# Routing a third batch to its experts inside attention, with sparse tiles in the last FFN and one dense batch instead of two

## What was changed

WAVE, the number of batches that are routed, goes from 2 to 3, so JT goes from 8 to 12, NT from 23 to 31 and the dense steps from 16 to 8. Batch 2's tail, gate, routing and scatter, and the tile table, are placed in groups 12 to 14 of attention; the places of all pieces are now stated in tables by group and unit. The last FFN begins with eleven tiles (3, 2, 3, 3), with the tail of batch 3 between them; then the first four dense steps have five tiles each beside them, and the last four have none. SyncE reads the table's row numbers four with one load. Several scratch buffers move to other places, and three batches, not two, get their expert rows added at the end from DRAM.

```diff
@@ -119,11 +119,24 @@
 ROW_W = D + 2
 UNUSED = 4096
 IN_RING, Y_RING = 8, 4
+READ = 4
 DENSE = (B - WAVE) * E
-TWO_TILES = 11
-GATE_AT, GATE_PARTS = 4, 6
-ROUTE_AT, TABLE_AT = 11, (15, 18, 20)
-SUM_AT = {14: 0, 15: 1}
+TILES_AHEAD = (3, 2, 3, 3)
+TILES_BESIDE = (5, 5, 5, 5, 0, 0, 0, 0)
+SUM_AT = {6: 0, 7: 1}
+GATE_PARTS = 6
+TAILS = {(4, 16): (0, 0), (5, 16): (0, 1), (6, 16): (0, 2), (7, 16): (0, 3),
+         (8, 16): (1, 0), (9, 16): (1, 1), (10, 16): (1, 2), (11, 16): (1, 3),
+         (12, 16): (2, 0), (12, 18): (2, 1), (13, 7): (2, 2), (13, 16): (2, 3)}
+NORMS = {(6, 6): 0, (10, 6): 1, (13, 5): 2}
+EXPS = {(7, 18): 0, (11, 18): 1, (13, 18): 2}
+GATES = {(7, 19): (0, 0), (7, 21): (0, 1), (8, 1): (0, 2), (8, 3): (0, 3), (8, 5): (0, 4), (8, 6): (0, 5),
+         (11, 19): (1, 0), (11, 21): (1, 1), (12, 1): (1, 2), (12, 3): (1, 3), (12, 5): (1, 4), (12, 6): (1, 5),
+         (13, 19): (2, 0), (13, 21): (2, 1), (14, 1): (2, 2), (14, 3): (2, 3), (14, 5): (2, 4), (14, 6): (2, 5)}
+ROUTES = {(8, 7): 0, (12, 7): 1, (14, 6): 2}
+SLOTS_AT = {(8, 8): 0, (12, 8): 1, (14, 7): 2}
+TABLE_STEPS = {(14, 11): 0, (14, 14): 1, (14, 17): 2}
+SCATTERS = {9: (0, range(0, 4)), 10: (0, range(4, 8)), 13: (1, range(0, 8)), 14: (2, range(0, 8))}
 SEL_GROUP, SEL_AT, POS_AT = 5, 7, 11
 
 
...
@@ -146,21 +164,17 @@
     return uses
 
 
-def tail_in(g):
-
-    return (g % GROUPS,) if g >= GROUPS else ()
-
-
-def routed(g):
-
-    return g // GROUPS - 2 if g % GROUPS == 0 and g // GROUPS - 2 in range(WAVE) else None
-
-
-def tile_steps(m):
-
-    first = 2 * min(m, TWO_TILES) + max(m - TWO_TILES, 0)
-    count = 2 if m < TWO_TILES else 1
-    return [i for i in range(first, first + count) if i < NT]
+def tiles_ahead(k):
+
+    first = sum(TILES_AHEAD[:k])
+    return range(first, first + TILES_AHEAD[k])
+
+
+def tiles_beside(m, half):
+
+    first = sum(TILES_AHEAD) + sum(TILES_BESIDE[:m])
+    middle, last = first + (TILES_BESIDE[m] + 1) // 2, first + TILES_BESIDE[m]
+    return range(first, middle) if half == 0 else range(middle, last)
 
 
 def slot_count(slot):
...
@@ -282,17 +296,18 @@
         GW, GK, GS = (small[:, n * T * E:(n + 1) * T * E].rearrange("p (t e) -> p t e", t=T) for n in range(3))
         NTE, FIRST, LAST, COUNT = (small[:, P + n * E:P + (n + 1) * E] for n in range(4))
         TE, TS = (small[:, 2 * P + n * NT:2 * P + (n + 1) * NT] for n in range(2))
-        QKV_A, QKV_B = (QKV[:, n * JT:(n + 1) * JT, :].rearrange("p n c -> p (n c)") for n in range(2))
+        QKV_A, QKV_B = (QKV[:, lo:hi, :].rearrange("p n c -> p (n c)") for lo, hi in ((0, JT), (JT, B * T)))
         XROW = QKV_A[:, 0:2 * JT * ROW_W].rearrange("p (k j c) -> p k j c", k=2, j=JT)
         QKV_A = QKV_A[:, 2 * JT * ROW_W:]
         YST = [QKV_A[:, n * D:(n + 1) * D] for n in range(Y_RING)]
         XTS = [QKV_A[:, (Y_RING + n) * P:(Y_RING + n + 1) * P] for n in range(2)]
+        TR = [QKV_A[:, (Y_RING + 2) * P + n * HID:(Y_RING + 2) * P + (n + 1) * HID] for n in range(2)]
         XT_IN = [QKV_B[:, n * ROW_W:(n + 1) * ROW_W] for n in range(IN_RING)]
-        QKV_B = QKV_B[:, IN_RING * ROW_W:]
-        TR = [QKV_B[:, n * HID:(n + 1) * HID] for n in range(2)]
-        TH = [QKV_B[:, (2 + n) * HID:(3 + n) * HID] for n in range(2)]
+        OH_FREE = [oh[:].rearrange("p h t q -> p (h t q)").bitcast(F32) for oh in OH]
+        TH = [OH_FREE[0][:, n * HID:(n + 1) * HID] for n in range(2)]
         WST = [*KZ_LATER[0], *KZ_LATER[1]]
-        YB = [[r[:, :].rearrange("p (t d) -> p t d", t=T) for r in pair] for pair in ((QS, VS), (PR, HXT))]
+        YB = [[r.rearrange("p (t d) -> p t d", t=T) for r in pair]
+              for pair in ((QS[:, :], VS[:, :]), (PR[:, :], HXT[:, :]), (OH_FREE[1][:, 0:L], OH_FREE[1][:, L:2 * L]))]
         XS = nc.dram_tensor("xs", [SLOTS, ROW_W], F32)
         YT = nc.dram_tensor("yt", [2 * JT * P, D], F32)
 
...
@@ -415,7 +430,10 @@
             sp.wait_ge(S["p2_done"], (NG - 2) * UNITS)
             for n in range(NT):
                 slot = n % IN_RING
-                row = sp.value_load(TABLE[0:1, n:n + 1], min_val=0, max_val=E * JT)
+                if n % READ == 0:
+                    _, read = nc.values_load_multi_w_load_instructions(
+                        TABLE[0:1, n:min(n + READ, NT)], engines=[mybir.EngineType.SP], min_val=0, max_val=E * JT)
+                row = read[n % READ]
                 if n == HG:
 
                     sp.wait_ge(S["p2_done"], (NG - 1) * UNITS)
...
@@ -431,8 +449,6 @@
 
                 sp.dma_start(out[:, seq(b), :], X[:, seq(b), :]).then_inc(S["stored"], 16)
 
-            sp.wait_ge(F[1]["acc"], E)
-            store(WAVE)
             sp.wait_ge(S["p2_done"], NG * UNITS)
             for slot in range(Y_RING):
                 sp.wait_ge(Y_OUT[slot], 16 * slot_count(slot))
...
@@ -598,30 +614,30 @@
             for g in range(NG):
                 b = g // GROUPS
-                if g % GROUPS == 2 and b:
-                    rstd("t", b - 1)
-                    if b + 1 < B:
-                        with_bias(b + 1, 4).then_inc(S["t_xb"], 1)
+                for a in range(WAVE):
+                    if (g, a) in ((6, 0), (10, 1), (13, 2)):
+                        rstd("t", a)
+                if g % GROUPS == 2 and b and b + 1 < B:
+                    with_bias(b + 1, 4).then_inc(S["t_xb"], 1)
+                if g in (SEL_GROUP, NG - GROUPS):
+                    attended(g - 1)
                 if g == SEL_GROUP:
-                    attended(g - 1)
                     pool.wait_ge(S["misc_free"], free("pos") + 1)
                 if g + 3 < NG:
                     onehot(g + 3)
-                if g and g != SEL_GROUP:
+                if g and g not in (SEL_GROUP, NG - GROUPS):
                     attended(g - 1)
                 if g % GROUPS == 0 and 2 <= b + 1 < B:
                     stacks(b + 1)
                 if g % GROUPS == 1 and 2 <= b + 1 < B:
                     values(b + 1)
-                for a in range(WAVE):
-                    lo = T * (g - GROUPS * a - 2 * GROUPS - 2 + a)
-                    if 0 <= lo < 2 * T:
-                        for n in range(lo, lo + T):
-                            scatter(a, n)
+                if g in SCATTERS:
+                    for n in SCATTERS[g][1]:
+                        scatter(SCATTERS[g][0], n)
             attended(NG - 1)
             for n in range(NT):
                 tile_out(n)
-                if n == 5:
+                if n == tiles_ahead(1)[-1]:
                     rstd("t", B - 1)
 
 
...
@@ -879,19 +893,20 @@
                 nc.scalar.activation(HID_T[n % 2][1][:, :], RELU[u % 4][:, :], ACT.Square).then_inc(s["square_act"], 1)
 
             tile_copy(0)
+            for k in range(4):
+                for i in tiles_ahead(k):
+                    tile_step(i)
+                if k in (0, 2):
+                    tail(B - 1, k)
             hidden(0)
+            t_exp(B - 1)
             for m in range(DENSE):
-                steps = tile_steps(m)
-                for i in steps[0:1]:
+                for i in tiles_beside(m, 0):
                     tile_step(i)
                 if m + 1 < DENSE:
                     hidden(m + 1)
-                if m in (1, 4):
-                    tail(B - 1, 0 if m == 1 else 2)
-                for i in steps[1:]:
+                for i in tiles_beside(m, 1):
                     tile_step(i)
-                if m == 5:
-                    t_exp(B - 1)
 
 
         @block.vector
...
@@ -1268,66 +1285,72 @@
             maxima(range(UNITS_Q, UNITS_Q + LEAD))
             gathered_kv(1)
             for g in range(NG):
-                b = g // GROUPS - 1
                 for u in range(UNITS):
                     maxima(scored_beside(g, u))
                     if (g, u) in MORE_ROUNDS:
                         rounds(1, 1)
                         if taken[1] == 2 * ROUNDS:
                             mask(1)
-                    if (g, u) == (SEL_GROUP, 2):
+                    if (g, u) == (SEL_GROUP + 1, 1):
                         row_numbers()
-                    if routed(g) is not None and u == ROUTE_AT + 1:
-                        slots(routed(g))
-                    if routed(g) == WAVE - 1 and u in TABLE_AT:
-                        table(TABLE_AT.index(u))
+                    if (g, u) in SLOTS_AT:
+                        slots(SLOTS_AT[g, u])
+                    if (g, u) in TABLE_STEPS:
+                        table(TABLE_STEPS[g, u])
                     if (g, u) == (SEL_GROUP, SEL_AT + 1):
                         dve.wait_ge(S["misc_full"], full("sel"))
                         marks(MISC).then_inc(S["misc_free"], 1)
                     if (g, u) == (SEL_GROUP, POS_AT + 1):
                         dve.wait_ge(S["misc_full"], full("pos"))
                         places(1, MISC).then_inc(S["misc_free"], 1)
-                    if GATE_AT <= u < GATE_AT + GATE_PARTS and g % GROUPS == 0 and b >= 1:
```

(134 more changed lines are left out.)

## The computation

```python
x = x + attn_a(layernorm(x))      # Haar wavelets, 16 heads
x = x + ffn(layernorm(x))
x = x + attn_b(layernorm(x))      # local band, top 128 keys, 64 global keys, 16 heads
x = x + ffn(layernorm(x))

def ffn(x, Wg, W1, W2):           # E = 8 experts, TOP_K = 2, hidden 256
    probs = softmax(x @ Wg)
    top_w, top_i = top_k(probs, 2)
    top_w = top_w / (sum(top_w) + 1e-8)
    combine = sum(one_hot(top_i) * top_w)       # a weight per row and expert, two of eight not zero
    h = square(relu(einsum('td,edh->teh', x, W1)))
    y = einsum('teh,ehd->ted', h, W2)
    return einsum('te,ted->td', combine, y)
```

## Baseline

| | before |
|---|---|
| time, median of 3 runs | 598.68 us (598.3 to 599.05) |
| the profiled execution's own time | 602.45 us |
| its span | 600.4 us |
| PE busy | 537.8 us (90%) |
| VectorE (DVE) busy | 410.6 us (68%) |
| ScalarE (ACT) busy | 359.1 us (60%) |
| GpSimd (POOL) busy | 256.0 us (43%) |
| chain that ended last | PE 63%, DVE 23%, issue 7%, ACT 3%, POOL 3% |

### Its profile

The page is one execution under the profiler, slowest core; times in us unless marked ns, Lnnn a source line. Parts: engine busy times, 40 slices in busy tenths (PEclk is TensorE's granted clock), DMA queues, the critical chain, the costliest instruction groups (busy, mean ns, idle before and its releaser), DMA issues.

```text
span 600.4 us, 13594 instructions
## 1 busy us (share of the span) xinstructions
PE 537.8 (90%) x4653; PEld 337.5 (56%) x4653; DVE 410.6 (68%) x1462; ACT 359.1 (60%) x782; POOL 256.0 (43%) x413
## 2 busy tenths in 40 slices
PE   5899999999876898999989997998878899999995
PEld 2477777676554454554445544554444444687874
DVE  2536658489998799999778678686677842343433
ACT  6466765667321366667655775667536575766762
POOL 1402001332307995445259866488720430242320
PEclk9999999999895799999999998999979999999998
DMA  7920000000000000000000000000000005243203
GB/s 230 310 64 2 1 1 1 2 1 11 0 2 8 9 14 14 12 15 11 6 14 12 14 8 9 13 14 26 26 13 9 27 19 177 81 133 126 73 29 103
DMA packets 28165, 24.57 MB, mean 41 GB/s; under 512 B 6705, under 2 KB 24501, under 8 KB 28097
## 3 DMA queue, kind: packets, MB, share of 16 engines
q1 hardware_dynamic: 26848, 21.59, 12.3%
q0 software_dynamic: 1248, 2.12, 1.1%
HBM read 7.29 MB, written 7.95 MB: 25 GB/s over the span
## 4 chain that ended last, share of the span: by engine, by line
PE 63%; DVE 23%; issue 7%; ACT 3%; POOL 3%; another core or an unknown queue 0%; DVEq 0%; ACTq 0%; POOLq 0%
PE BANK L1496 7%; PE BANK L1514 7%; PE BANK L1613 5%; PE BANK L1764 4%; PE BANK L1564 4%; PE BANK L1784 4%; PE BANK L1588 4%; DVE QST L1183 4%; PE BANK L1585 3%; PE BANK L1619 3%; DVE SW L1137 3%; PE BANK L1616 2%; DVE M L1135 2%; DVE QST L1186 2%; DVE X L1119 2%
## 5 line engine op out<-in xcount | busy, mean ns | idle before, releaser
L786 ACT ACTIVATE PT<-BANK 128x256 f32<-128x256 f32 (+2 forms) x352 | 158.4, 494 | 110.2 <-PE BANK L1588 84.1
L518 POOL TENSOR_SCALAR OH<-IOTA,POS 128x128 bf16<-128x128 bf16 x240 | 140.3, 606 | 2.2 <-DVE POS L1151 1.0
L1178 DVE CUSTOM_DVE_ANT_0 XN_a<-BANK,BANDQ 128x256 f32<-128x256 f32 (+1 forms) x128 | 62.5, 489 | 27.6 <-PE BANK L1564 24.9
L1514 PEld LDWEIGHTS BANK<-W,PT 128*128 128x128 f32 x512 | 62.5, 193 | 15.7 <-issue 14.9
L1178 DVE CUSTOM_DVE_ANT_0 XN_c<-BANK,BANDQ 128x384 f32<-128x384 f32 (+1 forms) x128 | 62.4, 488 | 11.9 <-PE BANK L1564 10.9
L1585 PE MATMUL BANK<-BANDK,IDB 128*128 128x128 bf16 x384 | 64.5, 223 | 1.7 <-ACT PT L786 0.8
L1514 PE MATMUL BANK<-W,PT 128*128 128x128 f32 x512 | 62.7, 276 | 0.0
L1496 PE MATMUL BANK<-XNT_ALL,W 128*128 128x512 f32 x128 | 62.1, 610 | 0.0
L525 POOL TENSOR_TENSOR SUM<-NRM 128x128 f32<-128x128 f32 x16 | 7.3, 459 | 124.2 <-DVE NRM L1199 124.2
L1585 PEld LDWEIGHTS BANK<-BANDK,IDB 128*128 128x128 bf16 x384 | 34.1, 99 | 41.9 <-ACT PT L786 21.8
L697 ACT ACTIVATE PT<-BANK 128x512 f32<-128x512 f32 x64 | 38.1, 598 | 32.2 <-PE BANK L1496 31.7
(11 more groups left out here) (296 smaller groups left out, 1168.7 us busy)
## 6 DMA issues: line engine op xcount, KB each, us to landing
xs<-W SPq DMA_DIRECT2D x1, 4225.0 KB, 19.3
KZB<-W SPq DMA_DIRECT2D x12, 256.0 KB
KZC<-W SPq DMA_DIRECT2D x11, 256.0 KB
W<-w SPq DMA_DIRECT2D x2, 1024.0 KB, 8.8
QKV<-xs SPq DMA_DIRECT2D x23, 65.0 KB
X<-x SPq DMA_DIRECT2D x4, 256.0 KB, 3.6
out<-X SPq DMA_DIRECT2D x4, 256.0 KB
KZB<-KALL SPq DMA_DIRECT2D x20, 36.0 KB, 1.9
```

Source lines behind the costliest of these rows:

```text
L518: last = nc.gpsimd.tensor_scalar(OH[g % 2][:, i, t, :], IOTA[:, :], POS[:, t, c:c + 1], None, ALU.is_equal)
L786: nc.scalar.activation(PT[u % PT_RING][:, 0:w], P2_BANK[u % SCORE_RING][:, 0:w], ACT.Exp, scale=SCALE).then_inc(S["exp_done"], 1)
L1178: nc.vector.tensor_tensor_reduce(out=JUNK[v % 2][:, 0:n], in0=P1_BANK[v % SCORE_RING][:, 0:n], in1=BANDQ[:, off:off + n], scale=1.0, scala ...
L1514: last = mm(DOWN_BANK[n % 2][:, t * P:(t + 1) * P], HID_T[n % 2][hh][:, t * P:(t + 1) * P], W2[:, e, hh, :], start=(hh == 0), stop=(hh == ...
```

## On the chip

The kernel now needs 2.8% less time.

The changed kernel takes 581.37 us (median, 580.72 to 583.2), beside 598.67 us (598.3 to 599.05) before: the ratio is 0.9716, with a 95% interval of 0.9693 to 0.9739, so 17.3 us less. The forecast was 14 us less and 584.5 us.

The account below looks back on a forecast made before the run. PE was taken to set the time in the last stage, from 507 us on. Terms of -20 + 3 + 1 + 2 gave -14 us, so 584.5 us was predicted, within 577 to 593 us.

Parts of the forecast that it names:

- -20 us of PE work in the last FFN: Last FFN: eight dense steps go (28.1 us), eight worst-case tiles come (8.1 us), so PE is relieved of 20.0 us.
- +3 for eleven tiles that run alone: Last FFN's tiles without dense steps: ScalarE paces them at 1.2 us each, batch 3's norm and gating less covered; 3 us lost.
- +1 for the steps with five tiles: Last FFN's four dense steps with five tiles: PE needs 8.6 us each, ScalarE little less; another 1 us lost.
- +2 for batch 2's routing in attention: Attention: batch 2's row numbers, gate and table cost 1.7 us of PE and partly hidden VectorE work; 2 us on the path.
- The step that failed first: Attention: only batch 2's added pieces were priced, at 2 us; moving the gates and routing of batches 0 and 1 got no term.
- what arrives of the 20 us of PE work: Last FFN: not all 20.0 us arrives; 3 us lost on lone tiles and batch 3's tail, 1 us on five-tile steps.
- The danger that was named: Last FFN: tile loads, started later, land only every 2.4 us; 31 tiles need 74 us, about 601 us total; slower: 0.04.
- The read of four row numbers with one load: Last FFN's tile loads: SyncE's single table read for four tiles helps it issue fast enough; no separate size given.

## Review

### Why the time came out near the forecast, with the gain in other places

The prediction gave -20 us of PE work in the last FFN, +3 for eleven tiles that run alone, +1 for the steps with five tiles and +2 for batch 2's routing in attention, together -14; measured are -17.3. The range held the time. Two of its steps did not hold, and their errors partly cancelled: what it priced is worth 8.2 us and not 14, and 9.4 us came from a place that it had not priced. That the time came out near 584.5 us is luck to that extent.

**The main causes of the outcome are two, of nearly equal size.** The new places of the gates and the routing of batches 0 and 1 inside attention are worth 9.4 us: put alone into the kernel before, they took it from 599.04 to 589.6 us, and taken back alone from the changed kernel they cost 9.3 (581.37 to 590.63). The rest of the change, sparse tiles for batch 2 in the last FFN and its routing in attention, is worth 8.2 us (589.6 to 581.37; the medians of the kernel before that were taken beside these two differ by 0.4 us).

**The step that failed first: the old batches' pieces were taken as moved, not as repaired.** The prediction priced only what batch 2 adds to attention. In the kernel before, whose attention passes through groups of 22 units, the six gate parts of a batch stood in six consecutive units, 4 to 9, and the routing matmuls at unit 11, one unit behind the division of unit 10. DVE came late to the division and PE, which takes its products in order, stood there. In the timeline of the kernel before that was one row of 26 routing matmuls at 444.42 us; the prediction took its 0.83 us of length as a price and passed over the 2.21 us of wait for DVE's division that the same row has in its bracket. The mask that these matmuls read was not late; in the program they also wait until the division has freed the buffer that they write. Ahead of the division DVE had its last gate parts, which they do not read, and maxima to do (timeline of the kernel before: the mask, the last maxima, the division, the routing):

```profile
439.83 0.18 DVE L948 TENSOR_SCALAR MSK<-GR 128x32 bf16<-128x32 f32 x1
...
442.56 0.76 DVE L1186 TENSOR_REDUCE QST<-BANK 128x4 f16<-128x256 f32 x2
443.23 0.45 DVE L1198 RECIPROCAL RD<-BANK 128x48 f32<-128x48 f32 x1
443.71 0.56 DVE L1199 TENSOR_TENSOR NRM<-BANK,RD 128x384 f32<-128x384 f32 x1
...
444.42 0.83 PE L1430 MATMUL BANK<-MSK,TRI 128*128 128x8 bf16 x26 [2.21 <-DVE NRM L1199]
```

The stretches of the kernel before around it (length; busy us of PE, PEld, DVE, ACT, POOL; clock, DMA share, GB/s) show the rest:

```profile
437.00:441.00 4.00, 3.31 (x42) 1.99 (x40) 3.76 (x15) 2.08 (x6) 0.98 (x2) 1.00 0.15 39
441.00:445.00 4.00, 1.17 (x28) 0.83 (x27) 3.64 (x12) 0.49 (x1) 0.56 (x2) 0.77 0.00 0
445.00:450.00 5.00, 5.00 (x77) 3.51 (x75) 2.31 (x8) 1.03 (x3) 0.35 (x1) 0.50 0.02 3
```

DVE is full (3.64 of 4 us) while PE does 1.17 of 4. Then it is the other way round: PE runs with a granted clock of 0.50, that is at 1.2 GHz, after it had stood, and DVE has only 2.31 of 5 us to do. What one engine loses in the wait, the other loses in part behind it. In the changed kernel the whole of group 12 keeps the full clock and is 4.7 us shorter; the first row is before, the second after:

```profile
432.88:458.44 25.56, 20.36 (x231) 11.46 (x231) 20.43 (x80) 12.25 (x30) 6.01 (x11) 0.87 0.04 9
```

```profile
427.22:448.08 20.86, 18.80 (x231) 10.91 (x230) 17.89 (x71) 12.41 (x29) 10.55 (x20) 1.00 0.05 11
```

DVE has 2.5 us less to do in the second, as the tile table and some gate parts moved to other groups; but with the table gone and only the gates and routing at the old units, group 12 still took 25.5 us, so the table's move is not the cause. Both halves of the placement count: with the routing alone back behind the division the changed kernel took 3.9 us more (585.26), with the gates back as well another 5.4. And it is not the routing's wait alone: with the gates at the old units and the routing three units later the kernel took 592.3 us, as the wait went to other products that DVE had to release. The page "PSUM — Partial Sum Buffer" of the Trainium skill, section "Engine vs sequencer instructions", says that VectorE's queue is strictly first in, first out and that matmuls start in program order; the trace agrees, as DVE's division started at 443.23 us, behind the gate parts, and PE, which went on without a pause behind the routing, idled for 2.21 us ahead of it.

The loss does not need the lower clock. With the gates and the routing alone back at the old places, group 8 took 22.77 us at the full clock (the first row), beside 19.03 in the changed kernel (the second), so 3.7 us of loss at the full clock; in the kernel before the same group took 22.98 us at a mean clock of 0.93:

```profile
353.42:376.19 22.77, 17.74 (x208) 9.54 (x207) 18.75 (x67) 14.20 (x34) 12.56 (x22) 1.00 0.04 10
```

```profile
354.36:373.39 19.03, 17.29 (x207) 9.57 (x206) 16.50 (x64) 14.25 (x33) 10.36 (x18) 1.00 0.05 11
```

For group 12 the share of the clock is not separated: it took 25.56 us at 0.87 before, and 25.51 at 0.93 with the old places alone put back.

**The step that was mis-sized: what arrives of the 20 us of PE work.** The prediction let eight dense steps (28.1 us) go and eight tiles (8.1 us) come, and put the loss in the last FFN at 4 us. The removed and added products cost what was said: dense products kept 1.72 and 1.79 us, and a tile alone 1.01. But the last FFN shrank by 10.5 us of the span, so 9.5 were lost and not 4. The four steps with five tiles take 10.1, 9.6, 9.6 and 9.6 us instead of 8.6, so 4.6 us more, where +1 was put in for all. In the first of them DVE also does gate parts of batch 3, and a down product waits 0.40 us for DVE. The opening takes 22.6 us for eleven tiles (11.1 us of PE) and the first parts of batch 3's tail, where 1.2 us a tile and small change had been put in; in undisturbed tiles of that stretch the pace is 1.28 us, as PEld, which brings each product's stationary operand into TensorE, waits 0.21 to 0.25 us for ScalarE's Square ahead of each down product; in four places an up product waits for ScalarE's copy, 2.7 us in all. In the kernel before PE's waits in the last FFN were 3.7 us. By difference (an estimate, 9.5 less 4.6) the opening and the rest of the stage lost 4.9 us, where 3 had been put in. ScalarE is not full in the steps with five tiles, busy for 6.75 of the 9.62 us between 546.46 and 556.08; that its Square and copy set the pace is read from the waits, and no run took them away.

Two possible causes of the long opening were tried, and neither sets it. Without table reads the time stayed (581.2 us) and the opening lost 1.0 us; without batch 3's layer norm the time stayed (581.4) and the opening lost 1.0; without both the opening lost 2.3 us and the median fell by 2.4, to 578.93, with overlapping intervals. About 20 us remain against 13.3 of products (eleven tiles, a transpose of the last group's output, and two transposes and the output projection of the tail: 0.44, 0.45, 0.89 and 0.45). At 1.28 us a tile these products make 16.3. With neither norm nor reads, the only waits of PE left in the opening end with ScalarE: 2.7 us of PE for its copy and 2.3 us of PEld for its Square. That its pace and its two copies in the tail (PE idle 0.84 us after each) make the rest is read from the traces.

**The step that held: batch 2 in attention costs about 2 us.** Beside the kernel before with the new places of the old batches, group 14, with batch 2's gates, routing and scatters, went from 14.28 to 16.2 us, group 6 grew by 0.8 and group 15 shrank by 0.5; with 0.2 us each in groups 12 and 13 that makes 2.6 us.

**The danger that was named came only in part.** The prediction saw a slower kernel if the tiles' loads, started later, landed only every 2.4 us. (Its sum for that case, 74 + 14 + 6 + 2 us on top of the 507 us at which it lets the stage begin, gives 603 us and not the stated 601.) The loads did start later: 2.1 us ahead of attention's last products (492.85 us, beside 494.99), where the kernel before had 10.4. But they were not that slow. Loads held PE for 1.5 us in all of the last FFN. Between 496 and 519 us 225 GB/s moved, over the 189 GB/s that the kernel before had shown between 500 and 510. The read of four row numbers with one load, counted on as a help, made SyncE's first four tiles 0.7 us shorter (7.03 instead of 7.70), and with one read for each tile the kernel took 582.89 us, not told apart from 581.37. The page "DMA: Bandwidth & Descriptors" of the Trainium skill, section "Latency and other measured facts", gives a `tensor_load` a floor of about 600 ns. Here a tile with a read of its own took 0.8 us more than one without (7.70 and 4.43 us for four), so the measured cost is above that floor.

### What to carry to other kernels

Read the bracket of idle time as well as the length: a small piece that PE waits for in program order costs the wait and what the waiting starves. When a change moves old pieces along with new ones, price each move on its own; here half of the gain was in pieces that the change moved in passing. Work taken from the engine that sets the time arrives only as far as its partners keep up; where the dense steps that covered their pace go, take the pace of the loop and not the busy time of that engine.

### What the hardware showed that was not expected

- SyncE, no reads: 4.43 us for four tiles, that is 1.1 us a tile for two loads. With one read of four numbers it is 7.03 us and with four reads 7.70, so that most of the cost of reading stays when four numbers are read at once.
- The granted clock fell to 0.50 for 445 to 450 us, after PE had been busy 1.17 of the 4 us ahead, and was at 1.00 again between 450 and 455 us, after PE had been busy throughout.
- A faster issue of loads (2.6 us less for the first four tiles) changed the kernel's time by 0.2 us, within the spread of its runs.
